# A plain fp32 value product in the fourth attention, x loaded inside the first attention, and the result stored block by block

**Profiler page.** The page is one execution under the profiler, slowest core; times in us unless marked ns, Lnnn a source line. Parts: engine busy times, 40 slices in busy tenths (PEclk is TensorE's granted clock), DMA queues, the critical chain, the costliest instruction groups (busy, mean ns, idle before and its releaser), DMA issues. The chain is left out here.

```text
span 1269.9 us, 15405 instructions
## 1 busy us (share of the span) xinstructions
PE 961.3 (76%) x5147; PEld 667.6 (53%) x5147; DVE 777.5 (61%) x1253; ACT 475.4 (37%) x672; POOL 427.3 (34%) x363
## 2 busy tenths in 40 slices
PE   3888786869999999305871439989987567769996
PEld 1565534656666666104661218844454245546885
DVE  4576554867777777465238963467744589844433
ACT  1454422326666666003321224334421155524130
POOL 4243211226766666222221353010001151226531
PEclk9897756889999999657995658989997879979998
DMA  7000102136778675712110023000001020013001
GB/s 276 1 2 1 51 0 89 74 101 239 264 241 298 236 234 197 301 71 75 58 59 0 1 67 116 1 18 2 1 1 66 1 97 12 1 34 115 1 1 66
DMA packets 31981, 110.09 MB, mean 87 GB/s; under 512 B 4320, under 2 KB 4640, under 8 KB 28576
## 3 DMA queue, kind: packets, MB, share of 16 engines
q1 hardware_dynamic: 24384, 84.47, 18.6%
q0 software_dynamic: 7520, 24.65, 5.9%
HBM read 130.07 MB, written 16.78 MB: 116 GB/s over the span
## 5 line engine op out<-in xcount | busy, mean ns | idle before, releaser
L1032 POOL DMA_INDIRECT f_picks<-f_turn_xn,f_target x47 | 111.6, 2375 | 70.7 <-ACT f_turn_xn L972 70.4
L1333 PE MATMUL banks<-f_t_dn,f_z 128*128 128x512 f32 x188 | 88.5, 593 | 0.6 <-issue 0.6
L206 PE MATMUL banks<-ident,a_turn_xn 128*128 128x128 f32 x64 | 16.2, 413 | 83.9 <-DVE a_turn_xn L214 83.9
L103 POOL TENSOR_TENSOR a_ahead_var_eps<-mean_var,eps 128x1 f32<-128x1 f32 x32 | 6.1, 191 | 199.1 <-DVE mean_var L99 199.1
L1167 DVE TENSOR_TENSOR f_gu_lo<-f_t_gu,f_gu_hi 128x2048 fp32r<-128x2048 f32 x24 | 55.1, 2294 | 13.9 <-ACT f_gu_hi L958 13.0
L1026 POOL DMA_INDIRECT f_turn_xn<-f_xn_rows,f_token x47 | 48.0, 1022 | 42.3 <-DVE f_token L1161 17.8
L1167 DVE TENSOR_TENSOR f_xn_lo<-f_t_gu,f_xn_hi 128x2048 fp32r<-128x2048 f32 x23 | 52.7, 2292 | 13.3 <-ACT f_xn_hi L958 13.3
L206 PEld LDWEIGHTS banks<-ident,a_turn_xn 128*128 128x128 f32 x64 | 11.2, 209 | 89.7 <-DVE a_turn_xn L214 89.6
L2142 ACT ACTIVATE a_e<-banks 128x1024 f32<-128x1024 f32 x32 | 32.8, 1024 | 52.5 <-PE banks L2241 52.4
L958 ACT CAST f_gu_hi<-f_t_gu 128x2048 fp32r x24 | 45.8, 1906 | 10.8 <-DMA f_t_gu<-in_f_gu 7.3
L97 DVE BATCH_NORM_STATS2 stat<-x_res 128x6 f32<-128x512 f32 x64 | 44.2, 691 | 6.4 <-DMA x_res<-in_x 4.5
(11 more groups left out here) (448 smaller groups left out, 2965.8 us busy)
## 6 DMA issues: line engine op xcount, KB each, us to landing
f_t_gu<-in_f_gu SPq DMA_DIRECT2D x47, 1024.0 KB
f_t_dn<-in_f_dn SPq DMA_DIRECT2D x47, 512.0 KB, 4.3
f_t_gu<-f_picks SPq DMA_DIRECT2D x6, 1024.0 KB, 8.1
raw<-in_ctx_turned SPq DMA_DIRECT2D x4, 1024.0 KB, 5.8
raw<-in_ctx_rows SPq DMA_DIRECT2D x4, 1024.0 KB, 4.8
f_xn_rows<-f_turn_xn SPq DMA_DIRECT2D x9, 256.0 KB, 2.3
x_res<-in_x SPq DMA_DIRECT2D x8, 256.0 KB, 4.8
a_ctx<-in_ctx SPq DMA_DIRECT2D x2, 1024.0 KB, 7.7
```

The costliest lines, as they stand in the source:

```text
L206: mm = pe.transpose(self.core.psum[:, self.first_bank + b % 2, c * P:(c + 1) * P], self.xn[:, b % self.rows, c * P:(c + 1) * P], self.core ...
L1032: pool.indirect_dma_start(dram["f0_picks_flat"], bass.IndirectOffsetOnAxis(ap=target[:, t:t + 1], axis=0), t_y[:, t % F0_BUFS, :], None).t ...
L1333: mm = pe.matmul(ps[:, TY_BANK + t % 2, :], t_zt[:, t % 2, c, :], t_dn[:, t % F0_BUFS, c, :], start=c == 0, stop=c == F0_IC - 1)
```

**Timings so far.**

| what | value |
|---|---|
| time, median of 3 | 1271.55 us (1267.75 to 1271.6) |
| profiled execution | 1271.67 us, its span 1269.9 us |
| mean granted clock of TensorE | 0.859 of full speed |
| TensorE, matmul | busy 961.3 us, 76% |
| VectorE | busy 777.5 us, 61% |
| ScalarE | busy 475.4 us, 37% |
| GpSimd | busy 427.3 us, 34% |

**Task.**

```python
x: (8, 128, 512) fp32      ctx: (8, 128, 512) fp32
for L in 0..3:
    x = x + xattn_L(layernorm(x), ctx)
    x = x + ffn_L(layernorm(x))
# xattn_3, per batch, over the 512 columns (each of 128 numbers)
scores = einsum(q, k) / sqrt(128)       # 512 x 512
attn   = softmax(scores)
out    = einsum(attn, v)                # 128 x 512
```

**Modification.** The loading stage is gone: the first attention loads x itself, with the statistics of the blocks placed among its own work. The fourth attention loads its values straight into an fp32 tile and makes the value product as one plain fp32 matmul for each chunk; the scale of its scores goes into the query's normalisation. The storing stage is gone: the last layer stores each block of x as it comes ready. The blocks of seven layers are built with `no_gpsimd_drain=True`; `Ahead.pool` ends with a wait, and one `pool.drain()` stands in the first feed-forward network.

```diff
@@ Ahead.pool
+        pool.wait_ge(self.rstd_ready, B)
-def load_inputs(core):  ...
-def store_output(core): ...
@@ l0_attention
+            first = Ahead(core, part, "in")
+            core.next = 1 - core.next
-            with nc.Block() as block:
+            with nc.Block(no_gpsimd_drain=True) as block:      # and in six more layers
@@ sync
+                    sp.dma_start(core.x[:, 0, :], dram["x"][0]).then_inc(x_loaded[0], 16)
+                    sp.dma_start(core.raw[:, 0, 0:A0_FIRST[-1]], dram["a0_first"]).then_inc(first_loaded, 16)
+                    sp.dma_start(core.raw[:, 1, :],
+                                 dram["mask"][0:HB].rearrange("b s -> (b s)").partition_broadcast(P))\
+                      .then_inc(first_mask_loaded, 16)
+                    for b in range(1, B):
+                        sp.dma_start(core.x[:, b, :], dram["x"][b]).then_inc(x_loaded[b], 16)
@@ gpsimd
-                    pool.tensor_copy(cols[:, :], first_cols).then_inc(cols_ready, 1)
+                    (memsets of eps, neg_half, ident; affine_select of ident)
+                    first.scale(pool, 0)
                     pool.wait_ge(cols_ready, 1)
+                    pool.wait_ge(first_mask_loaded, 16)
+                    for b in range(1, 3):
+                        first.scale(pool, b)
                     for b in range(B):
...
+                        if b == 1:
+                            for later in range(3, B):
+                                first.scale(pool, later)
@@ scalar
+                    act.wait_ge(first_loaded, 16)
+                    act.copy(cols[:, :], first_cols).then_inc(cols_ready, 1)
...                  (split_q(2) goes behind the exponents of unit 0)
@@ vector
+                    def statistics(b):
+                        dve.wait_ge(x_loaded[b], 16)
+                        first.dve(dve, b)
+                    statistics(0)
                     normalise(0)
                     dve.wait_ge(cols_ready, 1)
+                    dve.wait_ge(first_mask_loaded, 16)
                     key_mask(dve, 0, first_mask_ready, 0)
+                    statistics(1)
+                    statistics(2)
                     stack(0)
                     stack(1)
                     normalise(1)
+                    statistics(3)
+                    statistics(4)
                     maximum(0)
                     maximum(1)
+                    statistics(5)
                     values_biased(0)
...                  (statistics(6) and (7) behind lower(0))
@@ tensor
+                    pe.wait_ge(first_loaded, 16)
+                    pe.wait_ge(const_ready, 4)
...                  (project(2) goes behind keyed(1))
@@ l0_ffn, gpsimd
                 scatter(F0_TILES - 1)
+                pool.drain()
                 ahead.pool(pool)
@@ l3_attention
-        v_hi, v_lo = ...  (fp32r, split like other weights)
+        v = [sbuf(nc, lay, f"a3_v{h}", [P, NC, HT]) for h in range(HALVES)]
-        et_hi, et_lo = ...
+        et = sbuf(nc, lay, "a3_et", [P, 2, NC, D])
@@ sync
-                weights.load(sp)
+                for h in range(HALVES):
+                    sp.dma_start(chunked(v[h][:, :, :]), dram["ctx_turned"][h]).then_inc(v_loaded[h], 16)
@@ scalar
-                                   bias=shift[:, j:j + 1], scale=scale,
+                                   bias=shift[:, j:j + 1], scale=1.0,
-                    act.copy(columns(et_hi, j), turned_bank(j)).then_inc(et_hi_ready, 1)
+                    act.copy(columns(et, j), turned_bank(j)).then_inc(et_ready, 1)
-                    if j in (0, 4):
-                        weights.split_hi(act, [2 + j // 4])
@@ vector
+                dve.tensor_scalar(rstd[:, :], core.rstds(), scale, None, ALU.mult).then_inc(rstd_scaled, 1)
-                    dve.tensor_scalar(shift[:, j:j + 1], negmax[:, j:j + 1], scale, None, ALU.mult)\
-                       .then_inc(shift_ready, 1)
-                def turned_lo(j):
-                    dve.wait_ge(et_hi_ready, j + 1)
-                    dve.tensor_tensor(columns(et_lo, j), turned_bank(j), columns(et_hi, j).bitcast(F32),
-                                      ALU.subtract).then_inc(et_lo_ready, 1)
@@ tensor
-                        mm = matmul_split(pe, ps[:, Y_BANK + b % 2, :], v_hi[h][:, m, i * P:(i + 1) * P],
-                                          v_lo[h][:, m, i * P:(i + 1) * P], et_hi[:, b % 2, m, :],
-                                          et_lo[:, b % 2, m, :], m == 0, m == NC - 1)
+                        mm = pe.matmul(ps[:, Y_BANK + b % 2, :], v[h][:, m, i * P:(i + 1) * P],
+                                       et[:, b % 2, m, :], start=m == 0, stop=m == NC - 1)
@@ l3_ffn, sync
+                for b in range(B):
+                    sp.wait_ge(x_ready, b + 1)
+                    sp.dma_start(dram["out"][b], core.x[:, b, :]).then_inc(stored, 16)
+                sp.wait_ge(stored, 16 * B)
```

More of the change, by code:

```diff
@@ L65, in rstd, with rstds @@
         return self.rs[1 - self.next][:, b:b + 1]
+    def rstds(self):
+        return self.rs[1 - self.next][:, :]
     def end_layer(self):
@@ L323, in l0_attention @@
         loaded = core.sem("a0_loaded")
+        x_loaded = [core.sem(f"a0_x_loaded_{b}") for b in range(B)]
+        first_loaded, first_mask_loaded = core.sem("a0_first_loaded"), core.sem("a0_first_mask_loaded")
+        const_ready = core.sem("a0_const_ready")
         ctx_loaded = [core.sem(f"a0_ctx_loaded_{h}") for h in range(HALVES)]
@@ L398, in turned_o @@
                 return ps[:, V_BANK, :].rearrange("p (w r s) -> p w r s", w=A0_WINS, r=A0_PER_GROUP)
-            with nc.Block() as block:
+            with nc.Block(no_gpsimd_drain=True) as block:
                 @block.sync
                 def _(sp):
+                    sp.dma_start(core.x[:, 0, :], dram["x"][0]).then_inc(x_loaded[0], 16)
[5 more added lines that the diff above has]
+                        sp.dma_start(core.x[:, b, :], dram["x"][b]).then_inc(x_loaded[b], 16)
                     for h in range(HALVES):
@@ L419, in _ @@
                 def _(pool):
-                    pool.tensor_copy(cols[:, :], first_cols).then_inc(cols_ready, 1)
+                    pool.memset(core.eps[:, :], LN_EPS).then_inc(const_ready, 1)
+                    pool.memset(core.neg_half[:, :], -0.5).then_inc(const_ready, 1)
+                    pool.memset(core.ident[:, :], 0.0).then_inc(const_ready, 1)
                     for i in range(2):
@@ L424, in _ @@
                     pool.memset(mx[:, :, :], 0.0).then_inc(zeroed, 1)
+                    pool.wait_ge(const_ready, 3)
+                    pool.affine_select(out=core.ident[:, :], in_=core.ident[:, :],
+                                       compare_op=ALU.not_equal, fill=1.0, base=0,
+                                       pattern=[[-1, P]], channel_multiplier=1).then_inc(const_ready, 1)
                     pool.wait_ge(zeroed, 1)
@@ L481, in _ @@
                     split_k(1)
-                    split_q(2)
                     for u in range(UNITS + 1):
@@ L488, in _ @@
                             take_out(u - 1)
+                        if u == 0:
+                            split_q(2)
                         if u + 2 < UNITS:
@@ L502, in normalise @@
                     def normalise(b):
+                        dve.wait_ge(first.rstd_ready, b + 1)
                         if b >= 2:
@@ L579, in _ @@
                             lower(u)
+                        if u == 0:
+                            statistics(6)
+                            statistics(7)
                         if u + 2 < UNITS:
@@ L703, in _ @@
                     project_values(0)
-                    project(2)
                     turn_max(0)
@@ L709, in _ @@
                             keyed(2 * u + 1)
+                        if u == 0:
+                            project(2)
                         if u >= 1:
@@ L2495, in l3_attention @@
         c_lo = sbuf(nc, lay, "a3_c_lo", [P, B, D], F32R)
-        v_hi = [sbuf(nc, lay, f"a3_v{h}_hi", [P, NC, HT], F32R) for h in range(HALVES)]
-        v_lo = [sbuf(nc, lay, f"a3_v{h}_lo", [P, NC, HT], F32R) for h in range(HALVES)]
+        v = [sbuf(nc, lay, f"a3_v{h}", [P, NC, HT]) for h in range(HALVES)]
         pieces = []
@@ L2500, in l3_attention @@
             batches = slice(h * HB, (h + 1) * HB)
-            pieces += [(dram["ctx_rows"][h], chunked(c_hi[:, batches, :]), chunked(c_lo[:, batches, :])),
-                       (dram["ctx_turned"][h], chunked(v_hi[h][:, :, :]), chunked(v_lo[h][:, :, :]))]
+            pieces.append((dram["ctx_rows"][h], chunked(c_hi[:, batches, :]), chunked(c_lo[:, batches, :])))
         weights = Weights(core, "a3", pieces)
+        v_loaded = [core.sem(f"a3_v_loaded_{h}") for h in range(HALVES)]
         xn = sbuf(nc, lay, "a3_xn", [P, 2, D])
@@ L2507, in l3_attention @@
         e = sbuf(nc, lay, "a3_e", [P, 2, D])
-        et_hi = sbuf(nc, lay, "a3_et_hi", [P, 2, NC, D], F32R)
```

(59 more changed lines are left out.)

**Outcome.** The kernel now needs 2.8% less time.

The changed kernel takes 1233.24 us (median of 4 executions, 1230.7 to 1239.07) against 1271.57 us for the kernel before on the same chip. The ratio is 0.9723 with a 95% interval of 0.9684 to 0.9762: faster by about 35 us (0.0277 x 1271.57), between 30 and 40 by the interval.

What follows compares the result with a forecast made beforehand. The prediction took TensorE and VectorE together to bound the kernel where the change acts. Gains of 8 (start) + 15 (fourth attention) + 5 (end) + 2 (drains) = 30 us gave 1241 us, range 1227 to 1254.

Steps and rivals of the forecast that it cites:

- The drains: Layer boundaries: leaving out GpSimd's drain at seven of them may give 2 us.
- The start: Loading and first attention: first projection near 7 us instead of first matmul at 16.00; net gain about 8 us.
- the seven later statistics: Start: statistics after batch 0's stand in VectorE's queue, partly on the path, leaving a net gain of about 8 us.
- The fourth attention: Fourth attention: subtractions and short scalings leave VectorE, values no longer split, TensorE gains work; 15 us gained.
- VectorE's relief of 22 us: Fourth attention: 32 subtractions of 684 ns leave VectorE, 22 us by record, not kept whole.
- leaving out the split helps the ramp: Fourth attention: GpSimd and ScalarE no longer split the values, which helps the ramp; no separate size given.
- has slack: Fourth attention: 32 plain products add about 5 us to TensorE, busy 48.8 of 67.4 us before.
- the products coming in bursts: Fourth attention: products come on two jobs of four, so VectorE's relief is not kept whole; no separate size given.
- the chain of score, exponent and transpose: Fourth attention: this chain remains, so VectorE's relief is not kept whole; no separate size given.
- The end: Storing: with x stored block by block only the last store remains, gaining about 5 us.
- The way to slower: Fourth attention: plain products at 2.08 us per two records add 44 us to TensorE, giving about 1286 us; slower 0.02.

**Why the prediction was right, and which of its steps failed.**

The prediction of 1241 us (1227 to 1254) held the measured 1233.24 us, and the direction was right. The main cause of the measured outcome is four separate gains on the path. With each part put back alone, the kernel took 9.5 us more (loading stage and old first attention), 8.4 us more (GpSimd's drain behind the first feed-forward network), 13.5 us more (old fourth attention) and 5.7 us more (storing stage), by the differences of the ratios to the kernel before times 1271.57. They sum to 37.1 us, where the whole change measures 35.2 us by the same reckoning. Each difference of ratios is known only to some 7 us (8 for the last); the traces sharpen three of them: 7.6 us for the drain, 12 to 13 for the fourth attention and 5.7 for the store.

- **The drains, put at 2 us for seven boundaries, are the step that failed.** One boundary alone is worth 8.4 us by the time and 7.6 us by the trace, where the gap shrinks from 8.95 to 1.34 us; at the six other boundaries VectorE's idle time changed by 0.2 us at most. The prediction spread one small cost over all seven. The one that counts follows the only layer in which GpSimd issues indirect DMAs (94 of them); that these make its drain long was not tried. Its gap of 8.95 us stood in the trace of before, and the prediction names it nowhere.
- **The start, put at 8 us net, measured 9.5 us.** The first matmul comes at 6.05 us instead of 16.00, as estimated with 7. Up to the first exponents' scores (36.64 us before, 23.18 after) another 3.5 us are gained: in the timeline a table load of ScalarE of 1.28 us moved off the path, and one projection stands behind the scores instead of ahead of them. Of the 13.5 us some 9 are left at the end of the layer, by the means of the traces with the old and the new start. The prediction took about 1 us off for the seven later statistics (16.00 - 7 - 8). It had neither the 3.5 us nor a loss of 4 us, and that the two nearly cancel is luck; how much of the loss is the statistics' was not separated.
- **The fourth attention, put at 15 us, measured 13.5 us by the time and 12 to 13 by the trace, but for reasons partly other than those given.** The prediction put VectorE's relief of 22 us first. With a subtraction of the same length (684 ns) put back for every job, the layer grew only from 88.9 us (the changed layer at the same granted clock) to 94.2, of the 101.7 us of before: two fifths of the gain. The larger part, 7.0 us in the changed kernel's trace, lies in the second batch, where before two of VectorE's divisions were held to 2.60 and 4.43 us instead of 0.49 while GpSimd cut remainders of 128 x 2048. The prediction said that leaving out the split helps the ramp, but gave it no size and did not see the held divisions, which lose 6.0 us in the trace of before. That 15 came so near to 13.5 is partly luck.
- **That TensorE "has slack" for the plain products missed.** They cost what was worked out, two records of about 0.43 us for each product, 5 us in all. But TensorE went from 72% to 89% busy in the steady stretch, and a batch fell from 10.2 us only to 9.3. The prediction did say that VectorE's relief is not kept whole, but put that down to the products coming in bursts and to the chain of score, exponent and transpose, not to TensorE's load. With half of the products left out a batch fell to 8.7 us: TensorE's work was on the path, and the chain through both engines is close behind.
- **The end, put at 5 us, measured 5.7 us**: 2.45 us instead of 8.1 from the last x to the span's end. The Trainium skill, "DMA: Bandwidth & Descriptors", section "Anatomy of one DMA", puts a fixed cost of about 2 us on a DMA and most of that on the receipt of its write; its figure is for DMAs that GpSimd issues and these are issued by SyncE, but 2.45 us for the last block of 256 KB agree with a tail of that kind.
- **The way to slower did not come.** It needed plain products at the rate of the start, 2.08 us for two records. In the fourth attention the last eight records took 3.70 us, at a granted clock of 1.00. At the start of the changed kernel, where two records took 2.04 us, the granted clock reads 1.00 as well, so it does not tell the two stretches apart; what makes the start slow stays open.

**What to carry to other kernels.**

Look at the gap of every layer boundary by itself: here one of seven drains held nearly all that could be won, and moving it under a wait that GpSimd had anyway made it nearly free. When an instruction has one duration almost everywhere and several times that in two places, look which other engine's long instruction ends with it: as here, a long GpSimd operation over on-chip memory can hold VectorE's short one on the critical chain. Relief of the engine that ends last is worth only the distance to the next one; work it out from the busy shares with the new work on the other engine already added.

**What the runs showed of the hardware beyond what was expected.**

The granted clock differs between executions in stretches that the change does not touch, and the time with it. The second attention's score phase, by windows of ten microseconds at the same point of the program, before:

```profile
620.00:630.00 10.00, 9.95 (x67) 9.01 (x67) 1.04 (x3) 3.28 (x10) 4.55 (x1) 1.00 0.01 2
```

and after:

```profile
596.00:606.00 10.00, 10.00 (x51) 9.42 (x50) 0.91 (x3) 2.98 (x10) 4.53 (x1) 0.59 0.01 2
```

TensorE is busy all through both, at a mean granted clock of 1.00 (the 2.4 GHz level) and of 0.59 (most of the stretch at 1.2 GHz); in the whole stretch from there to the next layer the changed kernel loses some 7 us of its lead (24.3 us at 620.51 against 596.21, 17.5 us at 677.34 against 659.84). This is not the change: over all eight traces the second attention takes 107.2 to 108.1 us at a mean granted clock of 0.83 in four (among them the kernel before and three variants of the changed one), and 112.2 to 115.4 us at 0.77 to 0.79 in the other four, with 352 matmul rows in each. What decides between the two was not tried. In the changed kernel's profile the first attention's loop ended at 157.6 us, 2.5 to 4 us earlier than in the five runs that have the same code there. A difference of a few microseconds between two single traces therefore shows nothing by itself, unless it lies at one place with a cause of its own, such as the gap behind the drain.
